# Writing out the loops of a four-layer graph network, and two partial sums with a wait at every sum

### Which function is being tuned?

```python
h = relu(layernorm(x));  x = x + L0(h, adj)                 # relu(adj @ (h @ W) + b)
h = relu(layernorm(x));  x = x + L1(h, adj)
# L1, for every graph b and every pair of nodes (i, j):
hi = h @ W1[:H];  hj = h @ W1[H:]
y = relu(hi[i] + hj[j] + b1) @ W2 + b2                      # 128 x 128 x 128 per graph, then @ W2
y = layernorm(y) * gamma + beta
out[i] = sum_j adj[i, j] * y[i, j]
h = relu(layernorm(x));  x = x + L2(h, adj)                 # normalised adjacency
h = relu(layernorm(x));  x = x + L3(h, adj)                 # two small products, mask
```

### What does the change do?

Every loop on every engine is written out, so that group numbers, addresses and wait counts are constants. `wait_apart`, a wait followed by a step of a semaphore that nobody waits for, becomes a plain wait. U is kept in two partial sums instead of four: sum i of a group adds to part i modulo 2 and waits for `summed` at each sum, where before there was one wait for two sums. The fold of four parts into two goes, and `keep_u` adds the two parts itself. Between the reciprocal and the weights there are two sums instead of one. The diff, cut: places where the same line changes in the same way are left out.

```diff
+PARTIALS = 2
-        UP = share(RINGS + SLOTS * CW, GRING * QUAD * P).rearrange("p (h u l) -> p h u l", h=GRING, u=QUAD)
+        UP = share(RINGS + SLOTS * CW, GRING * PARTIALS * P).rearrange("p (h u l) -> p h u l", h=GRING, u=PARTIALS)
-        FOLD = sb("FOLD", [P, 2, P])
...
         def all_steps(eng, step):
             for q in range(SLOTS):
                 step(0, q)
-            with eng.Fori(1, ROUNDS) as r:
+            for r in range(1, ROUNDS):
...
-        def wait_apart(eng, semaphore, count):
-            eng.wait_ge(semaphore, count)
-            eng.sem_inc(passed, 1)
...
             def pool_pair(it, k):
-                wait_apart(pool, z_ready, 2 * group_at(it, k) + 4)
+                pool.wait_ge(z_ready, 2 * group_at(it, k) + 4)
...
-            with pool.Fori(0, ITERS - 1) as it:
+            for it in range(0, ITERS - 1):
                 for k in range(0, BODY, 2):
                     pool_pair(it, k)
...
             def inverse(m, k):
-                wait_apart(dve, std_ready, m + 1)
+                dve.wait_ge(std_ready, m + 1)
                 nc.vector.reciprocal(RSTD[:, pslot(k)], STD[:, pslot(k)]).then_inc(rstd_ready, 1)
...
-                    if first_unit(k) + i < QUAD:
-                        ins = nc.vector.tensor_scalar(UP[:, h, u, :], z, W[:, pslot(k), w:w + 1], None, ALU.mult)
+                    part = UP[:, h, u % PARTIALS, :]
+                    if first_unit(k) + i < PARTIALS:
+                        ins = nc.vector.tensor_scalar(part, z, W[:, pslot(k), w:w + 1], None, ALU.mult)
                     else:
-                        if u % 2 == 0:
-                            dve.wait_ge(summed, g * UG + (i - QUAD + 2))
-                        ins = nc.vector.scalar_tensor_tensor(out=UP[:, h, u, :], in0=z,
-                                                             scalar=W[:, pslot(k), w:w + 1], in1=UP[:, h, u, :],
+                        dve.wait_ge(summed, g * UG + (i - PARTIALS + 1))
+                        ins = nc.vector.scalar_tensor_tensor(out=part, in0=z, scalar=W[:, pslot(k), w:w + 1], in1=part,
                                                              op0=ALU.mult, op1=ALU.add)
                     ins.then_inc(summed, 1)
-            def fold(g, k):
-                wait_apart(dve, summed, g * UG + UG)
-                nc.vector.tensor_tensor(FOLD[:], UP[:, gslot(k), 0:2, :], UP[:, gslot(k), 2:4, :],
-                                        ALU.add).then_inc(folded, 1)
             def keep_u(g, k):
-                wait_apart(dve, folded, turn(g, k) * GRING + (1 + (HEAD + k) % BODY // GPG))
-                nc.vector.tensor_tensor(PB[:, bass.ds(g * UG - (GPG - 1) * UG, P)], FOLD[:, 0, :], FOLD[:, 1, :],
-                                        ALU.add).then_inc(u_kept, 1)
+                dve.wait_ge(summed, g * UG + UG)
+                nc.vector.tensor_tensor(PB[:, bass.ds(g * UG - (GPG - 1) * UG, P)], UP[:, gslot(k), 0, :],
+                                        UP[:, gslot(k), 1, :], ALU.add).then_inc(u_kept, 1)
             def pair(it, k):
...
-                    sums(before, k - 1, 1, (0, 1))
+                    sums(before, k - 1, 1, (0,))
                 inverse(m, k)
                 if later:
-                    sums(before, k - 1, 1, (2,))
+                    sums(before, k - 1, 1, (1, 2))
                 weights(m, k)
...
-            with pe.Fori(0, ITERS) as it:
+            for it in range(0, ITERS):
                 for k in range(BODY):
                     product(it, k)
```

More of the change, by code:

```diff
@@ L198, in cols4 @@
             return t[:, bass.ds(n * NB, NB)].rearrange("p (b o) -> p b o", o=1).broadcast_to([P, NB, P])
-        weights_in = sem("weights_in"); passed = sem("passed")
+        weights_in = sem("weights_in")
         const_step = sem("const_step"); pool_const = sem("pool_const"); ident_ready = sem("ident_ready")
@@ L227, in gnn_stack @@
         squared = sem("squared"); std_ready = sem("std_ready"); rstd_ready = sem("rstd_ready")
-        weight_ready = sem("weight_ready"); summed = sem("summed"); folded = sem("folded"); u_kept = sem("u_kept")
+        weight_ready = sem("weight_ready"); summed = sem("summed"); u_kept = sem("u_kept")
         deg_ready = sem("deg_ready"); deg_root = sem("deg_root"); dinv_ready = sem("dinv_ready")
@@ L278, in _ @@
                 sp.sem_inc(a_stored[c], 16)
-            with sp.Fori(1, ROUNDS) as r:
+            for r in range(1, ROUNDS):
                 for c in range(SLOTS):
@@ L310, in next_graph @@
             def next_graph(b, h):
-                wait_apart(sp, summed, b * P - (GRING - 1) * P)
+                sp.wait_ge(summed, b * P - (GRING - 1) * P)
                 load_graph(b, h)
                 load_rows(b, h)
-            with sp.Fori(1, GRAPHS // GRING) as t:
+            for t in range(1, GRAPHS // GRING):
                 for h in range(GRING):
@@ L371, in beta_term @@
             def beta_term(n, c, k):
-                wait_apart(pool, ln[1].h, n + 1)
+                pool.wait_ge(ln[1].h, n + 1)
                 nc.gpsimd.tensor_tensor(T1[c][:], rows4(BETAR), cols4(S, n), ALU.mult).then_inc(beta_prod, 1)
             def beta_add(n, c, k):
-                wait_apart(pool, beta_prod, n + 1)
+                pool.wait_ge(beta_prod, n + 1)
                 nc.gpsimd.tensor_tensor(chunk(X, n), chunk(X, n), T1[c][:], ALU.add).then_inc(beta_added, 1)
@@ L393, in pool_hidden @@
                 if first_unit(k) == 0:
-                    wait_apart(pool, staged[gslot(k)], turn(g, k) * 48 + 48)
+                    pool.wait_ge(staged[gslot(k)], turn(g, k) * 48 + 48)
                 for u in range(len(on_act(k)) + len(on_dve(k)), UG):
@@ L423, in scale_u @@
                 else:
-                    wait_apart(pool, l3_agg, n + (1 - SLOTS))
-                    wait_apart(pool, u_kept, n * NB + NB)
+                    pool.wait_ge(l3_agg, n + (1 - SLOTS))
+                    pool.wait_ge(u_kept, n * NB + NB)
                 nc.gpsimd.tensor_tensor(H[c][:], chunk(PB, n), rows4(GAMR), ALU.mult).then_inc(u_scaled, 1)
             def add_bias2(n, c, k):
-                wait_apart(pool, ln[2].h, n + 1)
+                pool.wait_ge(ln[2].h, n + 1)
                 nc.gpsimd.tensor_tensor(chunk(X, n), chunk(X, n), rows4(BIAS2R), ALU.add).then_inc(bias_added, 1)
@@ L447, in norm_relu @@
             def norm_relu(L, n, c, rs, nm, ready):
-                wait_apart(act, ready, n + 1)
+                act.wait_ge(ready, n + 1)
                 for b in range(NB):
@@ L544, in _ @@
                 act_pair(0, k)
-            with act.Fori(0, ITERS - 1) as it:
+            for it in range(0, ITERS - 1):
                 for k in range(0, BODY, 2):
@@ L586, in norm_var @@
             def norm_var(L, n, c):
-                wait_apart(dve, L.stats, n + 1)
+                dve.wait_ge(L.stats, n + 1)
                 for b in range(NB):
@@ L623, in stats1 @@
             def stats1(n, c, k):
-                wait_apart(dve, x1_ready, n + 1)
+                dve.wait_ge(x1_ready, n + 1)
                 norm_stats(ln[1], n, c)
@@ L676, in hidden @@
             def hidden(g, k):
-                wait_apart(dve, staged[gslot(k)], turn(g, k) * 48 + 48)
+                dve.wait_ge(staged[gslot(k)], turn(g, k) * 48 + 48)
                 for u in on_dve(k):
@@ L733, in pair @@
                 sums(g, k, 0)
-                if later and first_unit(k) == 0:
-                    fold(before, k - 1)
                 if k + 1 + RING < BODY or not isinstance(it, int) or it < ITERS - 1:
@@ L753, in _ @@
                 pair(0, k)
-            with dve.Fori(0, ITERS - 1) as it:
+            for it in range(0, ITERS - 1):
                 for k in range(0, BODY, 2):
@@ L759, in _ @@
             sums(GROUPS - 1, BODY - 1, 1)
-            fold(GROUPS - 1, BODY - 1)
             keep_u(GROUPS - 1, BODY - 1)
@@ L776, in stats2 @@
             def stats2(n, c, k):
-                wait_apart(dve, x2_ready, n + 1)
+                dve.wait_ge(x2_ready, n + 1)
                 norm_stats(ln[2], n, c)
@@ L796, in stats3 @@
             def stats3(n, c, k):
-                wait_apart(dve, x3_ready, n + 1)
+                dve.wait_ge(x3_ready, n + 1)
                 norm_stats(ln[3], n, c)
```

### What did one profiled run look like?

How to read it: one execution, slowest core, us unless ns; L and a number is a source line. 1 busy time by engine, 2 the same in 40 slices (tenths; PEclk the granted TensorE clock), 3 DMA queues, 4 the chain that set the end, 5 groups by cost and what they waited for, 6 DMA issues and landing times.

```text
span 2895.4 us, 90432 instructions
## 1 busy us (share of the span) xinstructions
PE 2654.5 (92%) x19809; PEld 2370.3 (82%) x19809; DVE 2640.5 (91%) x10717; ACT 2656.7 (92%) x18147; POOL 2569.3 (89%) x7022
## 2 busy tenths in 40 slices
PE   5789999999999999999999999999999999999978
PEld 4578888888888888888888888888888888888867
DVE  6869899999989989999998998999899899899988
ACT  6889999999999999999999999999999999999956
POOL 3599999999999999999999999999999999999732
PEclk9999999999999999999999999999999999999979
DMA  3310000000000000000000000000000000000012
GB/s 98 102 29 10 11 10 11 7 10 11 10 11 7 10 11 10 11 7 10 11 10 10 8 11 11 10 9 9 10 11 10 7 11 11 11 10 21 2 34 69
DMA packets 96483, 49.98 MB, mean 17 GB/s; under 512 B 30673, under 2 KB 95825, under 8 KB 95825
## 3 DMA queue, kind: packets, MB, share of 16 engines
q1 hardware_dynamic: 95824, 42.83, 5.4%
HBM read 23.93 MB, written 10.49 MB: 12 GB/s over the span
## 4 chain that ended last, share of the span: by engine, by line
POOL 62%; PE 12%; issue 9%; ACT 9%; DVE 6%; DMA 1%; SPq 0%; ACTq 0%; POOLq 0%; DVEq 0%
POOL ARENA L397 62%; ACT JUNK L523 6%; PE PS L914 6%; DVE ARENA L704 4%; PE PS L839 3%; PE PS L905 1%; ACT ARENA L450 1%; DMA ARENA<-in_adj 1%; ACT ARENA L509 1%; PE PS L950 1%; PE PS L875 0%; POOL ARENA L364 0%; PE PS L874 0%; DVE RSTD L685 0%; SPq L274 0%
## 5 line engine op out<-in xcount | busy, mean ns | idle before, releaser
L397 POOL TENSOR_SCALAR ARENA<-NAS,PBS 128x128 f32<-128x128 f32 x6912 | 2451.4, 377 | 116.6 <-PE PS L914 116.6
L523 ACT ACTIVATE JUNK<-PS 128x128 bf16<-128x128 f32 x8192 | 2187.3, 453 | 134.1 <-PE PS L914 134.1
L704 DVE SCALAR_TENSOR_TENSOR ARENA<-PS,W,ARENA 128x128 f32<-128x128 f32 x7936 | 2148.1, 332 | 43.1 <-issue 43.0
L523 ACT ACTIVATION_READ_ACCUMULATOR JUNK<-PS 128x1 f32 x8192 | 2133.3, 386 | 0.0
L914 PE MATMUL PS<-NW2C,ARENA 128*128 128x128 f32 x14848 | 2023.3, 278 | 0.0
L914 PEld LDWEIGHTS PS<-NW2C,ARENA 128*128 128x128 f32 x14848 | 1951.7, 195 | 50.2
L905 PE MATMUL PS<-AROWS,SEL 128*128 128x512 bf16 x2048 | 796.3, 389 | 95.6 <-DVE ARENA L704 84.3
L509 ACT ACTIVATE ARENA<-NAS,PBS 128x128 f32<-128x128 f32 x768 | 450.2, 600 | 0.4 <-POOL ARENA L368 0.4
L914 PE MATMUL PS<-W2C,ARENA 128*128 128x128 f32 x1536 | 321.5, 292 | 56.8 <-issue 48.2
L914 PEld LDWEIGHTS PS<-W2C,ARENA 128*128 128x128 f32 x1536 | 255.2, 192 | 139.9 <-issue 99.5
L905 PEld LDWEIGHTS PS<-AROWS,SEL 128*128 128x128 bf16 x2048 | 199.3, 97 | 200.1 <-DVE ARENA L704 158.4
(11 more groups left out here) (86 smaller groups left out, 863.4 us busy)
## 6 DMA issues: line engine op xcount, KB each, us to landing
ARENA<-in_adj SPq DMA_DIRECT2D x32, 256.0 KB, 3.6
a_scratch<-ARENA SPq DMA_DIRECT2D x16, 384.0 KB, 3.5
AROWS<-a_scratch SPq DMA_DIRECT2D x64, 96.0 KB, 2.0
X<-in_x SPq DMA_DIRECT2D x16, 256.0 KB, 3.7
PBS<-PB SPq DMA_DIRECT2D x64, 64.0 KB, 1.8
NAS<-NA SPq DMA_DIRECT2D x64, 64.0 KB, 2.1
ADJS<-in_adj SPq DMA_DIRECT2D x64, 64.0 KB, 1.9
out_x<-X SPq DMA_DIRECT2D x16, 256.0 KB, 2.4
```

The source lines that it names most:

```text
L397: ins = nc.gpsimd.tensor_scalar(HID[:, slot(k), u, :], NAS[:, gslot(k), :], PBS[:, gslot(k), j:j + 1], -BIG, ALU.min, ALU.max)
L523: ins = nc.scalar.activation(JUNK[:, b % (BANKS // 2), u, :], PS[:, b, u * P:u * P + P], ACT.Square, accum_out=VAR[:, slot(k), i:i + 1])
L704: ins = nc.vector.scalar_tensor_tensor(out=UP[:, h, u, :], in0=z, scalar=W[:, pslot(k), w:w + 1], in1=UP[:, h, u, :], op0=ALU.mult, op1=AL ...
```

### How long did it take before?

| | before |
|---|---|
| median of 3 runs | 2901.24 us (2899.64 to 2902.26) |
| profiled execution | 2897.08 us, span 2895.4 us |
| granted TensorE clock, mean | 0.965 |
| PE busy | 2654.5 us (92%), 19,809 instructions |
| DVE (VectorE) busy | 2640.5 us (91%), 10,717 |
| ACT (ScalarE) busy | 2656.7 us (92%), 18,147 |
| POOL (GpSimd) busy | 2569.3 us (89%), 7,022 |
| chain that ended last | POOL 62%, PE 12%, issue 9%, ACT 9%, DVE 6% |
| the sums, L704 on DVE | 7,936, mean 332 ns |
| instruction queues | 215 and 444 packets, 3.52 and 3.63 MB |

### What did the forecast say?

Four engines were taken as full at once in the middle layer, leaving only the loop turns' ends to win. 2901 - 122 (middle layer's ends) - 10 (outer layers) = 2769 us, range 2725 to 2830.

### Faster or slower?

New time over old: 0.9563, so faster.

The changed kernel takes 2774.31 us (median of four executions, 2773.16 to 2778.95) against 2901.75 us before: a ratio of 0.9563, 95% interval 0.9546 to 0.9580. The spans of the two profiled executions, 2895.4 and 2771.5 us, differ by 123.9 us.

A forecast was written before the change was run, and what follows sets the result against it.

The forecast's parts named there:

- Where the gain was to come from: Middle layer: four engines are full inside a loop turn, so only the turn ends, where GpSimd waits 6.1 us each, can be won.
- the loops' term: All loops written out: 20 ends of the middle layer at 6.1 us, 122 us, plus 10 us for the outer layers.
- The outer layers' loops: Short loops outside the middle layer: their ends, at the same price or less, were estimated to give 10 us.
- That is slack, not gain: VectorE: dropping the fold, separate waits and their semaphore steps wins no time, as ScalarE and GpSimd stay full.
- No stall from a wait at every sum: VectorE: each wait asks for the sum two before, begun 0.53 us earlier; a result passes within 0.34 us.
- The rival forecast of 3,130 us: VectorE: waits keep sums from overlapping, 1.06 us more per pair over 512 pairs, about 3,130 us; slower was given 0.09.
- the sums' term: VectorE's new sums and waits, without the fold: expected no stall and no gain, so nothing in the total.

### Why the prediction of 2769 us came out right, and which of its steps did not

The main cause: the ends of the loops' turns, above all TensorE's. With every loop written out and nothing else changed the kernel took 2796.11 us, 0.9655 of the kernel before run beside it (2894.90 us), so loops are 3.45 of the 4.37% won. In the second layer TensorE's loop is all of that: GpSimd's stretch of hidden tiles, from its first to its last, took 2568.0 us before, 2475.1 with TensorE's loop alone written out, and 2475.4 with every loop written out. The other loops gave some 9 us behind that stretch: GpSimd's wait after its last tile was 18.5 us before and with TensorE's loop alone written out, and 9.0 with every loop written out. The other 0.92% is nearly all the fold of the partial sums, which the change drops: an addition of the same size put back into the changed kernel, with its result unused, raised the ratio from 0.9563 to 0.9645.

- **Where the gain was to come from: right.** The prediction read that four engines are full inside a turn, and that GpSimd, full otherwise, stands still only at the ends. Its idle time went from 116.6 us to 0.0 in the second layer, and VectorE starts a sum every 0.26 us before and after. The page's shares (POOL 89%, PE 92%) did not tell this; the waits by line did, 104.0 us in 17 times.
- **The size of the loops' term: too large.** 122 us for 20 ends, from GpSimd's mean wait of 6.1 us, and 10 us for the outer layers made 132; the loops alone gave 3.45%, 100 us (107 by the profiled spans). The waits in the whole layer were 116.6 us, not 122. And GpSimd's own work grew by 24 us when only the loops went, from 2451.4 to 2475.4 us at 0.0 idle. Its tiles are held up more by operations of VectorE: in the start times of the traces 603 of its 6,912 tiles came over 30 ns late before, the waits at the turns' ends not counted, and 709 with the loops written out. VectorE's product that forms the adjacency weights held up 57 tiles before and 478 then, some 10 of the 24 us, and each hidden tile that VectorE forms held GpSimd up longer than before; why the two engines meet so is not shown. The outer layers' loops, put at 10 us, show next to no price: the layers behind the second one took 142.4 us before, 137.4 with TensorE's loop of the second layer alone written out, 138.0 with that loop only moved, and 136.7 with every loop written out, and ahead of the second layer nothing changed. The wait after GpSimd's last tile, for which the prediction had no term, gave 9.
- **"That is slack, not gain", of the fold and the separate waits: wrong.** The step judged the fold by VectorE's spare time. Its price is paid by GpSimd. GpSimd's tiles start 343 ns apart, and in the trace of the changed kernel every one of the 1,049 tiles that start later than that by 8 ns or more does so beside an operation of VectorE with two inputs from SBUF: some 120 ns where VectorE forms a hidden tile or adds two partial sums, some 26 ns where it forms the weights. With the loops out and the old sums, the fold and the hidden tile behind it cost 370 ns together. The 63 folds that fall beside GpSimd's tiles, at about 0.25 us each, are the 15.2 us by which GpSimd's stretch differs between the kernel with only the loops out (2475.4) and the changed one (2460.2); with the extra addition put back it was 2475.6. The Trainium skill, "SBUF — State Buffer", section "Who interferes with whom", says that a VectorE instruction with two SBUF inputs contends with a GpSimd instruction that reads SBUF, and one with at most one such input outside the 2-port modes does not. The trace agrees: the sums, which read one operand from PSUM, leave the 343 ns as they are. What is left, 0.1%, lies within the intervals; the separate waits and the new order of the sums have given no more than that.
- **No stall from a wait at every sum: right.** Start to start is 0.260 us after and 0.259 before (the prediction's 0.266 is the time of ten sums, the end of the last one included, divided by ten), VectorE has no idle time ahead of its sums, and the weights start 0.60 us after the reciprocal, with two sums between. The rival forecast of 3,130 us, in which every sum waits out the one before, did not come.
- So the total of 2769 stood against 2774.31 us by two misses that cancel: the loops' term some 25 to 32 us too large, the sums' term some 17 to 27 us too small. That the total fits within 6 us is luck; that the ends of TensorE's turns are most of the gain is not.

What a turn's end is, as the runs show it. With TensorE's loop alone written out in the kernel before, the time fell to 2804.29 us (0.9683); with that loop alone put back into the changed kernel it rose to 2809.16 us (0.9704). So its loop's end costs the kernel before more than twice what it costs the changed one. In the trace of before TensorE pauses 2.73 us behind the branch, issues a few instructions of the new turn, and pauses a second time for 3.00 us. Moving the loop's start by 128 instructions that do nothing removed the second pause and took 2862.59 us, 0.9899 of before; so this pause depends on where the loop starts in the stream of instructions. GpSimd's stretch fell by 50.6 us in that run, of the 92.9 that writing out TensorE's loop saves there; that leaves 42.3 us for the first pause. In the changed kernel with TensorE's loop put back there is only the first pause, and the stretch grew by 25.4 us; why that is less than 42.3 stays open. The Trainium skill, "Runtime: NRT & Kernel Launch", section "Instruction fetch mechanics", says that instructions are fetched ahead in sequence and in blocks, and that a taken branch to a place outside of what is held makes execution wait for a fetch. The trace agrees: at both pauses of all 20 ends of before a packet of 16,384 B starts on an instruction queue within 0.6 us of the pause's start, and with only the loops written out the two instruction queues move 159 and 303 packets instead of 215 and 444. That the second pause is such a fetch fits this; where a packet ends in the program was not seen.

TensorE's clock falls at an end as well, and the stretch of slow products is a part of what GpSimd then waits for. Stretches around one end of before (busy us (instructions) of PE, PEld, DVE, ACT, POOL; clock, DMA share, GB/s):

```profile
1048.00:1050.00 2.00, 1.99 (x17) 1.70 (x15) 2.00 (x10) 2.00 (x17) 2.00 (x7) 1.00 0.00 0
...
1054.00:1056.00 2.00, 0.00 (x0) 0.00 (x0) 2.00 (x10) 0.00 (x0) 2.00 (x7) 0.74 0.05 12
...
1058.00:1060.00 2.00, 2.00 (x10) 1.85 (x10) 0.61 (x2) 1.14 (x8) 0.00 (x0) 0.50 0.03 8
1060.00:1062.00 2.00, 2.00 (x12) 1.85 (x11) 0.00 (x0) 1.14 (x8) 0.00 (x0) 0.55 0.01 4
```

The granted clock is 1.00, the level of 2.4 GHz, ahead of the pauses, and 0.50, the level of 1.2 GHz, from 1056 to 1060 us, behind the second one. Eight products took 1.91 us there against 1.05 ahead of the pauses, and GpSimd, which waits for them, formed no tile from 1058 to 1062 us. The mean granted clock of the profiled executions was 0.965 before, 0.972 with the loop's start moved, 0.979 with TensorE's loop alone put back into the changed kernel, 0.986 with that loop alone written out, and 0.993 in the changed kernel. How much of an end's price is the pause and how much the slower clock behind it was not separated.

### What carries over to other kernels?

Look for the price of a loop in the waits at the end of a turn, on the engine that is full elsewhere, and count turns; where several engines loop, one engine's end can hold most of it, and writing out that one loop is nearly as good as writing out all (2804 against 2796 us here). An operation off the critical engine isn't free if it holds up the critical one: where GpSimd sets the pace, count what VectorE's operations with two SBUF inputs hold it up as GpSimd's time (about 0.25 us for a fold of 0.41 us here). When a forecast total comes out right, check its terms one by one: here two of them were off by more than ten us each, in opposite directions.

### What was not expected of the hardware?

The cost of a loop's end hangs on where the loop starts in the instruction stream: 128 instructions ahead of it that do nothing made GpSimd's stretch 50.6 us shorter over 20 ends, and the whole kernel 1.0% faster (29 us) although they themselves delayed the second layer by some 20 us. And written-out code was not dearer to fetch than a loop: 4.97 MB came over the instruction queues (2.61 + 2.36) against 7.15 MB (3.52 + 3.63), and TensorE's loop alone, put back into the changed kernel, raised the packets on its queue from 159 to 201. In the loops packets keep coming at every turn, about ten a turn on this queue against seven in the same time without loops.
